# Constant bf16 products for TensorE where it waits in the front of a routed-expert kernel, and one bank for the token rows of all groups

## The chip, the core and the metric

One core of one Trainium2 chip runs the kernel. The metric is the device time of one execution in microseconds (us); the profile is one execution taken by the hardware profiler.

## What is computed

A sequence block of eight sequences of 256 tokens with 128 features goes through two layers. The first is an adapter per domain (down to 32, GELU, a matrix chosen by the domain, up to 128, residual, layer norm). The second takes layer norm, a norm over time with a style per subject, a router that gives each token its best two of eight experts, and the experts themselves:

```python
hid = relu(einsum('nd,edf->nef', h_flat, exp_w1) + exp_b1)      # 8 experts, 128 -> 512
eout = einsum('nef,efd->ned', hid, exp_w2) + exp_b2             # 512 -> 128
y = einsum('ned,ne->nd', eout, combine)                         # two experts a token, with gates
return x + y
```

## The kernel before

**The front.** The eight sequences go in four groups `g` of two (512 tokens, columns of the transposed input `xT`). For a group TensorE runs `down(g)` (L774), `combine` (L780, L781: the group's adapter matrices into bank `bA`), `residual(g)` (L788) and `up(g)` (L798) into a bank `zb`; VectorE takes the moments of both layer norms; ScalarE scales (`hn`, L415); TensorE transposes it (`transpose_hn(g)`, L809, into a bank `yb`); VectorE takes the moments over time (L596) and works out the style; ScalarE applies it (`apply_style`, `h2`, L431). Then `logits(g)` multiplies the four blocks of `h2` with the router's eight columns (L816, eight records of 8 columns) and transposes the blocks back to rows (L820, into `tb[g % 2]`); ScalarE copies these into `packed_rows` (`take_rows`, L436). VectorE chooses the two experts (`choose(g)`, L617 to L631), `ranks(g)` (L830 to L835, bf16 products with ones) counts tokens before each one, `place(g)` (L636 to L649) gives the slots, and GpSimd scatters the rows to HBM (L369, eight indirect transfers a group).

**The table.** After groups 1, 2 and 3 a part of the table of tiles is written: `table_used`, `number(n)` (L842), `table_pick`, `look_up(n)` (L846, L847), `table_out`. SyncE reads it, and fetches for each tile the expert's first weights (`wst`, L300) and its 128 rows (`xrow`, L303).

**The loop.** 39 tiles of 128 rows: `turn(j)` (transpose, L906), `first(j)` (L913), relu on ScalarE (L497), `second(j)` (L922), bias and gate on VectorE (L744, L750), scatter to `ys` (L380). At the end `ys` is read back, added to the residual and stored.

**What sets the order.** Each engine runs one list that is written out by hand, and waits on semaphores. TensorE's list of the front ends with `up(3)`, `logits(0)`, `transpose_hn(1)`, `ranks(0)`, `logits(1)`, `transpose_hn(2)`, `ranks(1)`, `number(0)`, `look_up(0)`, `logits(2)`, `transpose_hn(3)`, `ranks(2)`, `number(1)`, `look_up(1)`, `logits(3)`, `ranks(3)`, `number(2)`, `look_up(2)`; then `turn(0)`, `turn(1)` and `first(0)` open the loop. So a late instruction of this list holds back all that follow. In fp32 each product leaves two records.

Of the kernel before, what the change touches and what calls it, by code (L numbers as in the profile page):

```python
# [15 lines left out]
BF16 = mybir.dt.bfloat16  # L16
# [6 lines left out]
P = 128  # L23
B, S, D = 8, 256, 128
A, NDOM = 32, 16
NSUBJ, SE = 32, 64
E, FF = 8, 512
GB = 2
G = B // GB
N = GB * S  # L30
TI = N // P
# [50 lines left out]
def program(nc, x_t, ids, adapt, style, route, wpack, w2, out, rows, ys):  # L82
    ctx = ExitStack()
    with ctx:
        def sb(name, shape, dt=F32):
            return ctx.enter_context(nc.sbuf_tensor(name, shape, dt))

        def bank(name):
            return ctx.enter_context(nc.psum_tensor(name, [P, 512], F32))

        def sem(name):
            return ctx.enter_context(nc.semaphore(name))

        def part(tile, at, name, rows=P):
            return tile[0:rows, at[name][0]:at[name][1]]
# [12 lines left out]
        ident = part(adapt_sb, ADAPT, "ident")  # L108
# [51 lines left out]
        h2 = [sb(f"h2_{i}", [P, N]) for i in range(2)]  # L160
# [22 lines left out]
        gap_e = sb("gap_e", [P, NT])  # L183
        gap_l = sb("gap_l", [P, NT])
        oh = sb("oh", [P, NT, 2, E])
        member = sb("member", [P, NT, E], BF16)
        region_b = sb("region_b", [1, TI + 1, E], BF16)
        before_b = sb("before_b", [P, P], BF16)
# [29 lines left out]
        tb = [bank(f"tb{i}") for i in range(2)]  # L218
# [12 lines left out]
        def logit_ps(g):  # L231
            return bA[:, g * TI * E:(g + 1) * TI * E].rearrange("p (i e) -> p i e", e=E)

        def rank_ps(g):
            return bB[:, g * (TI + 1) * E:(g + 1) * (TI + 1) * E].rearrange("p (i e) -> p i e", e=E)
# [3 lines left out]
        def table_ps(n, which):  # L239
            _, t0, t1 = STAGES[n]  # L240
            return bB[0:1, 304 + which * (t1 - t0):304 + (which + 1) * (t1 - t0)]


        ld_second = sem("ld_second")
        ld_ids, ld_adapt, ld_style, ld_route = sem("ld_ids"), sem("ld_adapt"), sem("ld_style"), sem("ld_route")
        ld_xt = [sem(f"ld_xt{g}") for g in range(2)]
        zeros_done, ones_done, consts_done = sem("zeros_done"), sem("ones_done"), sem("consts_done")
        pool_link, dve_link, act_link = sem("pool_link"), sem("dve_link"), sem("act_link")
        subj_onehot, down_done, hid_done = sem("subj_onehot"), sem("down_done"), sem("hid_done")
# [12 lines left out]
        logits_done, h2t_done, rows_done = sem("logits_done"), sem("h2t_done"), sem("rows_done")  # L262
# [14 lines left out]
        def need(eng, s, value):  # L277

            if value > 0:
                eng.wait_ge(s, value)  # L280
# [105 lines left out]
        def _(act):  # L386
# [47 lines left out]
            def take_rows(g):  # L434
                act.wait_ge(h2t_done, g + 1)
                sc.activation(packed_rows[:, g * TI:(g + 1) * TI, :, 0:D],  # L436
                              tb[g % 2][:, :].rearrange("p (i d) -> p i d", d=D)[:, :, None, :].to_broadcast([P, TI, 2, D]),
                              ACT.Copy).then_inc(rows_done, 1)

            def gates(g):  # L440
# [27 lines left out]
            rstd_of(1, 1)  # L468
            rstd_of(2, 0)
            take_rows(0)  # L470
            gates(0)
            normalise(1)
            rstd_of(3, 0)
            rstd_over_time(1)
            apply_style(1)
            rstd_of(2, 1)
            take_rows(1)
            gates(1)
            normalise(2)
# [30 lines left out]
        def _(dve):  # L510
            v = nc.vector
            linked = [0]

            def link(ins):

                linked[0] += 1
                ins.then_inc(dve_link, 1)
                dve.wait_ge(dve_link, linked[0])

            dve.wait_ge(ld_ids, 16)  # L520
            link(v.tensor_copy(dom_f[:, :], ids_sb[:, 0:B]))
            link(v.tensor_scalar(dom_c[:, :], dom_f[:, :], 0.0, float(NDOM - 1), ALU.max, ALU.min))
# [245 lines left out]
        def _(pe):  # L768
            te = nc.tensor

            def down(g):
                pe.wait_ge(ld_xt[min(g, 1)], 16)
                for j in range(GB):
                    last = te.matmul(hid_ps[g][HALF * j:HALF * j + A, :], down_T, xT[:, g, j * S:(j + 1) * S],  # L774
                                     start=True, stop=True)
                last.then_inc(down_done, 1)

            def combine(g, ps):
                seqs = slice(g * GB, (g + 1) * GB)
                te.matmul(ps, w_sel[:, seqs, :].rearrange("p c k -> p (c k)"), up_rep, start=True, stop=False)  # L780
                return te.matmul(ps, rest[:, seqs, :].rearrange("p c k -> p (c k)"), up_ext, start=False, stop=True)  # L781

            def residual(g):
                pe.wait_ge(ld_xt[min(g, 1)], 16)
                need(pe, centred, TI * (g - 1))
                for c in range(GB):
                    for h in range(H):
                        te.matmul(x0_ps(g, c, h), xT[:, g, (c * H + h) * P:(c * H + h + 1) * P], ident,  # L788
                                  start=(c == 0 and h == 0), stop=False)

            def up(g):
                if g:
                    pe.wait_ge(M1_done, GB)
                else:
                    pe.wait_ge(M2_done, GB)
                pe.wait_ge(hid_done, GB * (g + 1))
                for h in range(H):
                    last = te.matmul(zb[g % 2][:, h * GB * D:(h + 1) * GB * D], hid[:, g, h * P:(h + 1) * P], M2[:, g, :],  # L798
                                     start=False, stop=(h == H - 1))
                last.then_inc(up_done, 1)  # L800

            def transpose_hn(g):
                if g < 2:
                    pe.wait_ge(hid_done, GB * G)
                else:
                    pe.wait_ge(h2_done, GB * (g - 1))
                for i in range(TI):
                    pe.wait_ge(hn_done, TI * g + i + 1)
                    last = te.transpose(yb[g % 2][:, i * P:(i + 1) * P], hn[g % 2][:, i, :], ident)  # L809
                last.then_inc(hnT_done, 1)  # L810

            def logits(g):
                pe.wait_ge(h2_done, GB * (g + 1))
                need(pe, logits_taken, g)
                for i in range(TI):
                    last = te.matmul(logit_ps(g)[:, i, :], h2[g % 2][:, i * P:(i + 1) * P], rw_sb, start=True, stop=True)  # L816
                last.then_inc(logits_done, 1)
                need(pe, rows_done, g - 1)
                for i in range(TI):
                    last = te.transpose(tb[g % 2][:, i * P:(i + 1) * P], h2[g % 2][:, i * P:(i + 1) * P], ident)  # L820
                last.then_inc(h2t_done, 1)

            def ranks(g):
                if g == 0:
                    pe.wait_ge(consts_done, 3)
                pe.wait_ge(member_done, g + 1)
                need(pe, at_done, 2 * g - 1)
                need(pe, table_done, g - 1)
                ps = rank_ps(g)
                te.matmul(ps, ones_b[0:1, :], region_b[:, :, :], start=True, stop=False)  # L830
                te.matmul(ps[:, 0:TI, :], before_b[:, :], member[:, g * TI:(g + 1) * TI, :], start=False, stop=False)
                for i in range(NT):
                    first = max(i - g * TI + 1, 0)
                    if i < (g + 1) * TI:
                        last = te.matmul(ps[:, first:, :], ones_b[:, :],  # L835
                                         member[:, i, None, :].to_broadcast([P, TI + 1 - first, E]),
                                         start=False, stop=(i == (g + 1) * TI - 1))
                last.then_inc(rank_done, 1)

            def number(n):  # L840
                pe.wait_ge(used_done, n + 1)
                te.matmul(nth_ps, before_b[:, :], used_b[n][:, :], start=True, stop=True).then_inc(nth_done, 1)  # L842

            def look_up(n):
                pe.wait_ge(pick_done, n + 1)
                te.matmul(table_ps(n, 0), q_id, pick[n][:, :], start=True, stop=True)  # L846
                te.matmul(table_ps(n, 1), q_expert, pick[n][:, :], start=True, stop=True).then_inc(table_mm, 1)  # L847

            pe.wait_ge(ld_adapt, 16)
            pe.wait_ge(oh_done, 1)  # L850
            te.matmul(v_ps, eb_sb, oh_v[:, :], start=True, stop=False)
# [18 lines left out]
            for g in range(1, G):  # L870
                last = combine(g, M_ps[1][:, (g - 1) * D:g * D])
# [10 lines left out]
            transpose_hn(0)  # L882
            residual(3)
            up(3)
            logits(0)
            transpose_hn(1)
            ranks(0)
            logits(1)
            transpose_hn(2)
            ranks(1)  # L890
            number(0)
            look_up(0)
            logits(2)
            transpose_hn(3)
            ranks(2)
            number(1)
            look_up(1)
            logits(3)
            ranks(3)
            number(2)  # L900
            look_up(2)

            def turn(j):
# [116 lines left out]
```

## Time and profile before

| | us |
|---|---|
| median of 3 runs | 168.4 (167.68 to 169.57) |
| the profiled execution | 166.77 |
| its span, first to last instruction | 164.9 |
| TensorE busy | 114.7 |
| VectorE busy | 85.2 |
| ScalarE busy | 75.0 |
| GpSimd busy | 77.1 |
| mean granted TensorE clock | 0.821 |

Busy times are sums over the span. The page also cuts the span in 40 slices of about 4.1 us with a digit for the busy share of each engine and for TensorE's granted clock (1.00 in a table is 2.4 GHz, 0.50 is 1.2 GHz). PEld is TensorE's loading of weights. "idle before it <- X" names what ended the wait; the chain of work that ended last is followed back from the last instruction.

### The profile page before, as it was taken

What the parts mean: (1) busy time and instruction counts of PE and PEld (TensorE: products, weight loads), DVE (VectorE), ACT (ScalarE), POOL (GpSimd) and SP (SyncE); (2) the same over time, 40 slices, a digit from 0 to 9 for tenths busy, and PEclk for the clock granted to TensorE, in tenths of its full rate; (3) what the DMA queues carried; (4) which work ended last, traced back from release to release, by engine and by line L of the source; (5) the groups of instructions that cost most, each with busy time, mean ns of one, the idle gap of its engine ahead of it and who ended that gap; (6) DMA issues with size and microseconds to landing.
All of it is one profiled execution on the core that took longest, in us unless ns stands there. A gap on an engine that the chain in (4) does not pass through costs nothing.

```text
span 164.9 us, 3476 instructions
## 1 busy us (share of the span) xinstructions
PE 114.7 (70%) x886; PEld 103.7 (63%) x886; DVE 85.2 (52%) x401; ACT 75.0 (45%) x234; POOL 77.1 (47%) x93
## 2 busy tenths in 40 slices
PE   0399995440640645369999999999999999991000
PEld 0165784320520535259999899999999999990000
DVE  1862988989549394732343334443344433342093
ACT  3046462653452652306665466556665556660000
POOL 8810000005766746777777645544555444555000
PEclk9999969755555555558999999999999999999655
DMA  4913900000111115982899978888878888400595
GB/s 132 318 40 68 405 38 4 0 0 16 61 56 32 48 48 137 291 282 81 216 327 253 297 237 235 252 248 240 240 222 235 246 246 246 142 15 0 167 395 201
DMA packets 18002, 27.71 MB, mean 168 GB/s; under 512 B 2985, under 2 KB 10286, under 8 KB 17856
## 3 DMA queue, kind: packets, MB, share of 16 engines
q1 hardware_dynamic: 14128, 19.84, 41.5%
q0 software_dynamic: 2272, 4.24, 7.4%
q10 hardware_dynamic: 1584, 3.42, 6.0%
q8 instruction: 8, 0.13, 0.3%
q14 instruction: 10, 0.08, 0.2%
HBM read 21.60 MB, written 6.33 MB: 169 GB/s over the span
## 4 chain that ended last, share of the span: by engine, by line
PE 62%; DVE 21%; DMA 7%; ACT 4%; issue 3%; POOLq 0%; SPq 0%; ACTq 0%; POOL 0%
PE zb L913 22%; PE yb L922 20%; DMA xT<-x_t 3%; PE bA L816 3%; PE zb L788 3%; PE tb L906 3%; PE zb L798 2%; DMA y<-ys 2%; PE yb L809 2%; DVE st L561 2%; DVE st_t L596 2%; DVE x L765 2%; ACT h L431 2%; DVE x L763 2%; DVE x L586 1%
## 5 line engine op out<-in xcount | busy, mean ns | idle before, releaser
L497 ACT ACTIVATE act<-zb,wst 128x128 f32<-128x128 f32 x156 | 44.5, 368 | 35.5 <-PE zb L913 35.4
L380 POOL DMA_INDIRECT ys<-ysb,xrow x39 | 38.3, 983 | 31.0 <-DVE ysb L750 28.6
L369 POOL DMA_INDIRECT rows<-packed_rows,slot x32 | 31.1, 971 | 41.1 <-issue 36.2
L913 PE MATMUL zb<-hT,wst 128*128 128x128 f32 x312 | 42.6, 281 | 0.7 <-ACT act L497 0.4
L922 PE MATMUL yb<-w_sb,act 128*128 x312 | 41.1, 275 | 0.0
L913 PEld LDWEIGHTS zb<-hT,wst 128*128 128x128 f32 x312 | 39.0, 196 | 1.5 <-issue 1.4
L922 PEld LDWEIGHTS yb<-w_sb,act 128*128 128x128 f32 x312 | 37.9, 192 | 0.0
L744 DVE TENSOR_TENSOR yb<-yb,wst 128x128 f32<-128x128 f32 x39 | 11.4, 292 | 42.9 <-PE yb L922 42.9
L816 PE MATMUL bA<-style_sb,h 128*128 128x8 f32 x32 | 6.7, 337 | 9.4 <-ACT h L431 9.4
L816 PEld LDWEIGHTS bA<-style_sb,h 128*128 128x128 f32 x32 | 6.3, 293 | 10.2 <-ACT h L431 10.2
L739 DVE COPY hT<-tb 128x128 f32<-128x128 f32 x39 | 11.0, 285 | 2.7 <-PE tb L906 2.5
L750 DVE TENSOR_SCALAR ysb<-yb,xrow 128x128 f32<-128x128 f32 x39 | 11.5, 296 | 1.4
L906 PE MATMUL tb<-adapt_sb,xrow 128*128 128x128 f32 x39 | 11.0, 287 | 0.2 <-issue 0.2
L809 PE MATMUL yb<-adapt_sb,hn 128*128 128x128 f32 x16 | 4.7, 407 | 5.8 <-ACT hn L415 5.8
L809 PEld LDWEIGHTS yb<-adapt_sb,hn 128*128 128x128 f32 x16 | 2.8, 184 | 7.7 <-issue 6.5
L415 ACT ACTIVATE hn<-x,nmr,rstd 128x128 f32<-128x128 f32 x16 | 6.6, 483 | 1.3 <-DVE nmr L569 1.1
L436 ACT ACTIVATE packed_rows<-tb 128x1024 f32<-128x1024 f32 x4 | 4.1, 1026 | 6.5 <-PE tb L820 6.5
L431 ACT ACTIVATE h<-yb,aff_b,aff_s 128x256 f32<-128x256 f32 x8 | 4.1, 559 | 6.0 <-DVE aff_b L612 6.0
L763 DVE TENSOR_TENSOR x<-x,y 128x512 f32<-128x512 f32 x4 | 2.8, 691 | 7.3 <-DMA y<-ys 7.3
L788 PEld LDWEIGHTS zb<-adapt_sb,xT 128*128 128x128 f32 x32 | 5.7, 261 | 1.0 <-issue 0.8
L788 PE MATMUL zb<-adapt_sb,xT 128*128 128x128 f32 x32 | 6.2, 356 | 0.0
L906 PEld LDWEIGHTS tb<-adapt_sb,xrow 128*128 128x128 f32 x39 | 5.7, 148 | 0.5 <-issue 0.4
(139 smaller groups left out, 124.4 us busy)
## 6 DMA issues: line engine op xcount, KB each, us to landing
wst<-wpack SPq DMA_DIRECT2D x39, 322.0 KB, 3.7
xrow<-rows SPq DMA_DIRECT2D x39, 65.0 KB, 3.3
w_sb<-w ACTq DMA_DIRECT2D x1, 2048.0 KB, 7.7
y<-ys SPq DMA_DIRECT2D x4, 512.0 KB, 5.1
result<-x SPq DMA_DIRECT2D x4, 256.0 KB, 2.3
xT<-x_t SPq DMA_DIRECT2D x1, 768.0 KB, 7.7
ys<-ysb,xrow POOLq DMA_INDIRECT x39, 3.7
rows<-blank ACTq DMA_DIRECT2D x8, 65.0 KB
```

Source lines behind the costliest of these rows:

```text
L369: gp.indirect_dma_start(out=rows.rearrange("q p c -> (q p) c"), out_offset=bass.IndirectOffsetOnAxis(ap=slot[:, i, k:k + 1].bitcast(U32), ...
L380: gp.indirect_dma_start(out=ys[:, :], out_offset=bass.IndirectOffsetOnAxis(ap=xrow[j % NX][:, D:D + 1].bitcast(U32), axis=0), in_=ysb[j % ...
L497: sc.activation(act_t[j % 2][:, f, :], zb[j % 2][:, f * P:(f + 1) * P], ACT.Relu, bias=b1[:, f:f + 1]).then_inc(act_a, 1)
L739: v.tensor_copy(hT[j % 2][:, :], tb[j % 2][:, 0:P]).then_inc(hT_done, 1)
L744: v.tensor_tensor(yb2[j % 2][:, :], yb[j % 2][:, 0:D], wst[j % NW][:, WPACK["b2"][0]:WPACK["b2"][1]], ALU.add)\
L750: v.tensor_scalar(ysb[j % NY][:, :], yb2[j % 2][:, :], xrow[j % NX][:, D + 1:D + 2], None, ALU.mult).then_inc(ysb_done, 1)
L788: te.matmul(x0_ps(g, c, h), xT[:, g, (c * H + h) * P:(c * H + h + 1) * P], ident, start=(c == 0 and h == 0), stop=False)
L809: last = te.transpose(yb[g % 2][:, i * P:(i + 1) * P], hn[g % 2][:, i, :], ident)
L816: last = te.matmul(logit_ps(g)[:, i, :], h2[g % 2][:, i * P:(i + 1) * P], rw_sb, start=True, stop=True)
L906: te.transpose(tb[j % 2][:, 0:P], xrow[j % NX][:, 0:D], ident).then_inc(rowT_done, 1)
L913: mm = te.matmul(zb[j % 2][:, f * P:(f + 1) * P], wst[j % NW][:, f * P:(f + 1) * P], hT[j % 2][:, :], start=True, stop=True)
L922: mm = te.matmul(yb[j % 2][:, 0:D], act_t[j % 2][:, f, :], mine[:, f, :], start=(f == 0), stop=(f == FC - 1))
```

## The change

VectorE sets a bf16 tile `warm_b` (128x512) to 1.0 as its first instruction. TensorE gets `keep_busy(n)`: n products of 512 columns of `warm_b` with its first 128 columns, into bank `tb[1]`, which nothing reads afterwards. It is called once at the head of TensorE's list, and 14 times between the steps from `up(3)` to `look_up(2)`, 105 products in all, with the counts shown. The rows of all groups go through `tb[0]`, so that `tb[1]` is free; `logits(g)` waits for `take_rows(g - 1)` instead of `take_rows(g - 2)` before its transposes.

```diff
+        warm_b = sb("warm_b", [P, FF], BF16)
...
+        warm_done = sem("warm_done")
...
             def take_rows(g):
                 act.wait_ge(h2t_done, g + 1)
                 sc.activation(packed_rows[:, g * TI:(g + 1) * TI, :, 0:D],
-                              tb[g % 2][:, :].rearrange("p (i d) -> p i d", d=D)[:, :, None, :].to_broadcast([P, TI, 2, D]),
+                              tb[0][:, :].rearrange("p (i d) -> p i d", d=D)[:, :, None, :].to_broadcast([P, TI, 2, D]),
...
+            v.memset(warm_b[:, :], 1.0).then_inc(warm_done, 1)
             dve.wait_ge(ld_ids, 16)
...
+            def keep_busy(n):
+
+                for _ in range(n):
+                    te.matmul(tb[1][:, :], warm_b[:, 0:P], warm_b[:, :], start=True, stop=True)
+
...
-                need(pe, rows_done, g - 1)
+                need(pe, rows_done, g)
                 for i in range(TI):
-                    last = te.transpose(tb[g % 2][:, i * P:(i + 1) * P], h2[g % 2][:, i * P:(i + 1) * P], ident)
+                    last = te.transpose(tb[0][:, i * P:(i + 1) * P], h2[g % 2][:, i * P:(i + 1) * P], ident)
...
+            pe.wait_ge(warm_done, 1)
+            keep_busy(13)
             pe.wait_ge(ld_adapt, 16)
...
             up(3)
+            pe.wait_ge(hid_done, 2 * GB)
+            keep_busy(9)
             logits(0)
+            keep_busy(13)
             transpose_hn(1)
             ranks(0)
+            keep_busy(20)
             logits(1)
+            keep_busy(9)
             transpose_hn(2)
             ranks(1)
+            keep_busy(4)
             number(0)
+            keep_busy(11)
             look_up(0)
+            keep_busy(6)
             logits(2)
             transpose_hn(3)
             ranks(2)
+            keep_busy(8)
             number(1)
+            keep_busy(1)
             look_up(1)
+            keep_busy(1)
             logits(3)
+            keep_busy(4)
             ranks(3)
+            keep_busy(4)
             number(2)
+            keep_busy(2)
             look_up(2)
```

## Rows read from the trace of the kernel before

**Rows 1.** The page's 40 slices: TensorE's granted clock, in tenths.

```profile
PEclk9999969755555555558999999999999999999655
```

**Rows 2.** Stretches: length; busy us (instructions) by engine; granted clock; DMA share, GB/s.

```profile
7.00:13.60 6.60, 6.60 (x26) 3.47 (x26) 3.19 (x8) 1.89 (x5) 1.59 (x7) 1.00 0.26 100
...
20.40:23.90 3.50, 3.50 (x13) 3.14 (x14) 2.92 (x20) 2.28 (x8) 0.00 (x0) 0.51 0.19 82
...
30.70:75.00 44.30, 19.75 (x128) 15.18 (x127) 29.12 (x188) 17.95 (x49) 25.34 (x26) 0.50 0.30 92
75.00:149.00 74.00, 73.52 (x652) 72.81 (x651) 29.63 (x113) 44.28 (x156) 42.11 (x43) 1.00 0.77 221
```

**Rows 3.** The chain that ended last, 10 to 25 us: start, us, what.

```profile
10.51 2.01 PE zb L788 x8
12.52 1.00 PE yb L774 x4
...
13.79 0.56 PE yb L774 x4
...
18.69 1.09 PE zb L788 x8
...
20.32 1.85 PE zb L798 x4
...
23.88 0.92 PE zb L798 x4
```

**Rows 4.** The timeline, early front: start, us, engine, line, operation, idle before it.

```profile
6.14 0.24 PE L851 MATMUL bB<-oh_v,adapt_sb 16*32 16x8 f32 x2 [6.14 <-DVE oh_v L528]
...
9.44 0.19 PEld L774 LDWEIGHTS tb<-xT,adapt_sb 128*32 128x32 f32 x4 [0.25 <-DMA xT<-x_t]
...
25.27 0.76 DVE L596 BATCH_NORM_STATS2 st_t<-yb 128x6 f32<-128x256 f32 x2 [0.50 <-PE yb L809]
```

**Rows 5.** The timeline at the first two `logits`.

```profile
29.51 1.06 PE L816 MATMUL bA<-style_sb,h 128*128 128x8 f32 x8 [2.52 <-ACT h L431]
...
31.33 1.02 ACT L436 ACTIVATE packed_rows<-tb 128x1024 f32<-128x1024 f32 x1
...
41.50 1.88 PE L816 MATMUL bA<-style_sb,h 128*128 128x8 f32 x8 [4.95 <-ACT h L431]
...
44.35 1.03 ACT L436 ACTIVATE packed_rows<-tb 128x1024 f32<-128x1024 f32 x1 [2.20 <-PE tb L820]
```

**Rows 6.** The chain, the last `ranks`, the first tiles and a later one.

```profile
68.32 0.50 PE bB L835 x16
...
72.67 2.04 PE zb L913 x8
...
74.93 1.01 PE zb L913 x8
...
82.64 0.89 PE zb L913 x8
```

**Rows 7.** The timeline: TensorE's waits ahead of four more steps.

```profile
34.65 1.53 PE L809 MATMUL yb<-adapt_sb,hn 128*128 128x128 f32 x4 [3.35 <-ACT hn L415]
...
63.95 1.88 PE L816 MATMUL bA<-style_sb,h 128*128 128x8 f32 x8 [0.41 <-ACT h L431]
...
70.30 0.19 PE L842 MATMUL bB<-used_b,before_b 128*128 128x1 bf16 x1 [1.49 <-DVE used_b L660]
71.21 0.23 PE L846 MATMUL bB<-pick,route_sb 128*1 128x22 f32 x2 [0.72 <-DVE pick L666]
```

**Rows 8.** Waits from 0 to 80 us: who for whom, us in total, times, longest.

```profile
DVE logits_sb L617 <- PE bA L816: 5.6, 3, 2.7
...
DVE dom_f L521 <- DMA ids_sb<-ids: 3.4, 1, 3.4
```

**Rows 9.** SyncE's first fetch of rows, and the page's time of such fetches to landing.

```profile
63.05 0.34 SPq L303 DMA_DIRECT2D xrow<-rows  x1
...
xrow<-rows SPq DMA_DIRECT2D x39, 65.0 KB, 3.3
```

## The prediction

> **What bounds the kernel now.** I read the 40 slices first [rows 1]. TensorE's granted clock is near full in the first slices, at half from about 31 to 75 us, and full again until 150. A table of stretches sets the work beside it [rows 2]: in the 44.3 us from 30.7 to 75.0 TensorE works 19.75 us at 0.50 (1.2 GHz), VectorE 29.12, and none is full; in the 74 us behind them TensorE works 73.52 at 1.00 (2.4 GHz). So the loop is TensorE's, at the clock that it can have, and the front is a chain that goes from engine to engine. The change can take nothing from the loop. It can only make the loop begin earlier.
>
> The chain of work shows how the two levels look. The eight records of L788 take 2.01 us at 10.5 and 1.09 us at 18.7; the four of L774 take 1.00 at 12.5 and 0.56 at 13.8 [rows 3]. The table grants 1.00 from 7.0 to 13.6 [rows 2], yet the pace there is half of what the same lines do behind it: I take it that the engine starts at half clock, that the record lacks the beginning, and that the full clock comes at about 13.6 after some 6 us of near continuous work. It falls to half once more at 20.4, behind a stretch of small products, and is back at 23.9 [rows 2]: the four records of L798 take 1.85 us in it and 0.92 after it [rows 3].
>
> **The price of a filler.** No row shows a bf16 product of 512 columns. The nearest are the sixteen of the last `ranks`, 560 columns in all (12 of 40, then 32, 24, 16 and 8), at half clock: 0.50 us [rows 6], or 0.9 ns a column, so a filler is at most 0.46 us at half clock. The other bound is a fp32 record of 256 columns: 1.85 / 4 = 0.46 at half and 0.92 / 4 = 0.23 at full clock [rows 3]. The two agree at half, so I take 0.46 and 0.23. The Trainium skill's page "TensorE: Matmul & The Clock Gate" (section "Wait — 56ns, not 53.3ns?") states 426.7 and 215.7 ns for 512 columns; by it every sum of fillers below would be 6 to 7% smaller.
>
> **Start of the kernel.** VectorE waits 3.4 us for the ids [rows 8] and TensorE has nothing before 6.14 [rows 4]; the memset is hidden in the first wait, and if it were not, an us of it would still lie ahead of 6.14. Thirteen fillers from about 1.3 us end at 7.3 if all are at half clock, and at about 6 if the full one comes on the way. What they hold back is L851 and L774 of `down(0)`. With the full clock then, `down(0)` and `combine(0)` are done early, but `down(1)` waits for the second part of `xT`, which landed at 9.44 [rows 4]. So of this stretch only what follows counts: `down(1)` 1.00 to 0.56, L788 2.01 to 1.09, `down(2)` 1.00 to 0.56, together 1.8 us up to `up(0)`. If the fall at 20.4 goes too, VectorE's wait of 0.50 us at 25.27 [rows 4] goes with it: 2.3 us at most. At worst nothing is raised and the fillers hold `down(0)` back by up to 0.9 us. Between these I go by the row nearest: the clock fell at 20.4 behind thin work, and the stretch from 6 to 9.44 becomes as thin once it runs at full clock, with a wait for a transfer in it. I expect a fall there, with `down(1)` alone at full clock: 0.5 us.
>
> **The middle.** Here the terms are on the path, since VectorE waits for L816 three times, 5.6 us in all [rows 8].
> - `logits(1)`: at full clock from the first L816 to `take_rows` 31.33 - 29.51 = 1.82 us; at half 44.35 - 41.50 = 2.85 [rows 5]. ScalarE's gates and the next `hn` follow at once: 1.0 us gained.
> - `logits(2)` and `logits(3)`: VectorE waits for the eight L816, 1.88 at half [rows 5, 7], 1.06 at full clock [rows 5]: 0.8 each.
> - `ranks`: half of 0.50 for the last [rows 6], less for the short ones: 0.3 in all.
> - The first two tiles: 2.04 + 1.01 = 3.05 us, against 2 x 0.89 = 1.78 [rows 6]: 1.25.
>
> Sum of the middle: 1.0 + 1.6 + 0.3 + 1.25 = 4.15 us if the clock is full throughout.
>
> **Do the fillers fit?** At 0.23 us: 20 take 4.6 us in the wait of 4.95 ahead of `logits(1)` [rows 5]; 13 take 3.0 in 3.35 ahead of `transpose_hn(1)`; 2 take 0.46 in 0.72 ahead of `look_up(2)` [rows 7]; the first 9 take 2.1 in 2.52 [rows 5]. They fit, and cost nothing, but with 0.3 to 0.4 us to spare: at 0.46 us they overrun, and since TensorE runs its list in order, the step behind them and all engines that wait for it are late. Ahead of `logits(3)` there is room for one filler (a wait of 0.41 [rows 7]), and one more stands ahead of `look_up(1)`; around them TensorE has only L842, L846 and eight L816 of 8 columns. That is thinner than the stretch behind which the clock fell at 20.4. So I expect a fall to half there, and `logits(3)` to gain nothing: -0.8 us. The 4, 4 and 2 fillers behind it bring dense work back, so I leave the gain of the first two tiles.
>
> **The rest.** Using `tb[0]` for all groups makes the transposes of `logits(g)` wait for `take_rows(g - 1)`; that of group 0 ends at 32.35 and `logits(1)` begins at 41.50 [rows 5]: nothing. If `take_rows` came as late as the next `logits`, its 1.0 us would show. `turn(0)` needs its rows: fetched at 63.05, in 3.3 us, so there at 66.4 [rows 9], against a `turn(0)` just before 72 us. SyncE's fetch hangs on the scatters, and these on `place`, which moves with the front; 5 us of cover are left even if it did not move, and would be used up only at a gain of 5 in the middle with nothing gained ahead of the scatters.
>
> **The sum.** 0.5 + 4.15 - 0.8 = 3.85, rounded to 3.9 us. The profiled execution (166.77, of which 164.9 are span) would become 162.9. It lies 1.6 us under the median of the runs, 168.4; the same 3.9 us from that give 164.5, and this is what I forecast.
>
> **Rivals.**
> - *Full clock everywhere.* The early 2.3 and all of the 4.15: 6.45 us, 161.95. For it: 105 dense products. Against it: the thin stretches named above. Chance 0.17.
> - *A late fall that stays.* The clock falls before `logits(3)` and is not back for the first tiles; the fillers of 4, 4 and 2 take twice their time. Gone are 1.25, and the overrun: 4 take 1.84 us in a wait of 1.49 ahead of `number(2)` and 2 take 0.92 in 0.72 [rows 7], 0.55 together, and those ahead of `ranks(3)` add between nothing and 0.9, say 0.6. 3.9 - 1.25 - 1.15 = 1.5, 166.9. Before, the clock took until 75.0 to come back though TensorE was dense from 72.7 on [rows 2, 6]. Chance 0.14.
> - *Clock up, but not on the path.* VectorE's and ScalarE's own work absorbs all but the first tiles: 168.4 - 1.25 = 167.1. VectorE is busy two thirds of the stretch [rows 2], which speaks for it; its 5.6 us of waits for L816 [rows 8] speak against. [...] Chance 0.10.
> - *Fillers at half clock.* Place: the 13 ahead of `transpose_hn(1)` and the 20 ahead of `logits(1)`. If the clock falls behind the eight L816 of `logits(0)`, as it did at 30.7 [rows 2], they take 6.0 and 9.2 us in 3.35 and 4.95 [rows 5, 7]: 6.9 us late. This decides once more than 3.9 us are lost, that is, about 17 fillers at 0.46 beyond their room. Then 168.4 - 3.9 + 6.9 = 171.4. Against it: nine fillers stand ahead of `logits(0)`, and dense work raised the clock three times in the trace. Chance 0.09, with the case that constant operands do not raise the clock at all.
>
> **Chances and range.** The forecast has the remaining 0.50. A measurement of this kernel tells about 1% from no change, 1.7 us. Faster by more: 0.50 + 0.17 + half of the late fall, 0.74. Within 1%: the other half and the hidden case, 0.17. Slower: 0.09. For 8 in 10 the range reaches down to the full clock everywhere with 0.5 for the spread of the runs, 161.4, and up past the hidden case to 167.6; left out are the overrun and the lower edge. The forecast's own range, with the early term anywhere from -0.9 to 1.8 and the fall of 0.8 or not, is 162.4 to 165.9.
>
> **What would show it.** The first L774 and L788 at 0.56 and 1.09 us instead of 1.0 and 2.0; a granted clock near 1.00 from 24 to about 55 us, with a half before the loop; L816 at 1.06 in `logits(1)` and `logits(2)`; the first L913 of the loop near 70 us at 0.9 to 1.1 for eight; the loop at 1.9 us a tile as before. I am wrong if fillers run at 0.46 us with a wait of VectorE or ScalarE for TensorE behind them, if the waits for L816 fade and the loop still begins near 72, or if `turn(0)` waits for rows.

## The result

The changed kernel takes 162.38 us in the median (160.72 to 163.06), the kernel before 168.99 in the same comparison: a ratio of 0.960, with a 95% interval of 0.950 to 0.971. That is 6.6 us or 4.0% less; I had forecast 164.5, 3.9 us less. In three later comparisons the kernel before had medians of 167.6, 167.7 and 168.3 us, so the gain may be anything from 5 to 6.6 us. Executions more than 1.5% above the fastest of their kernel are left out of all ratios and medians here. The profiled execution took 163.06 us with a span of 161.1, so in the two profiles the difference is 3.7 us, smaller than in the medians: the profiled execution of before lies under all the runs of its comparison, that of after is the slowest of its four.

`keep_busy` is called 14 times in all: once at the head of TensorE's list and 13 times between the steps, not 14 times there.

The granted clock of the changed kernel in the page's 40 slices, and its fillers among the page's groups (line, engine, operation, count; busy us, mean ns of one; idle before; 5 of the 105 records are missing in this trace):

```profile
PEclk9999879999999999999999999999999999999555
...
L777 PE MATMUL tb<-warm_b 128*128 128x512 bf16 x100 | 26.1, 400 | 1.7 <-DVE warm_b L522 1.5
```

The long row of fives of [rows 1] is gone. By stretch (length; busy us and instructions of PE, PEld, DVE, ACT, POOL; granted clock; DMA share, GB/s):

```profile
9.70:18.60 8.90, 8.74 (x56) 6.30 (x56) 6.54 (x26) 5.55 (x11) 1.02 (x3) 1.00 0.55 201
18.60:22.10 3.50, 3.50 (x13) 3.12 (x14) 2.88 (x21) 2.10 (x8) 0.00 (x0) 0.51 0.22 91
22.10:66.00 43.90, 35.72 (x232) 19.70 (x236) 34.13 (x214) 20.56 (x57) 21.62 (x23) 1.00 0.20 59
66.00:82.00 16.00, 14.20 (x117) 13.25 (x117) 5.37 (x21) 7.88 (x28) 12.34 (x13) 1.00 0.93 265
82.00:145.00 63.00, 62.31 (x549) 61.23 (x547) 25.32 (x98) 36.63 (x129) 33.49 (x35) 1.00 0.78 216
```

Where before had 44.3 us at 0.50 [rows 2], after has 43.9 us at 1.00. The short fall that lay at 20.4 to 23.9 is still there, 1.8 us earlier. From 82 to 145 us TensorE is busy 62.31 of 63, nearly as it was in the loop of before; but in the 16 us ahead of that it is busy 14.20, with the DMA engines at 0.93.

The chain of work gives the places. Start, us, what; L796, L806, L824 and L937 are L788, L798, L816 and L913 of before:

```profile
10.32 1.09 PE zb L796 x8
...
18.70 2.00 PE zb L806 x4
...
39.69 1.06 PE bA L824 x8
...
51.98 1.07 PE bA L824 x8
...
59.58 1.07 PE bA L824 x8
...
67.20 1.13 PE zb L937 x8
...
68.44 0.89 PE zb L937 x8
```

Against before, `logits(1)` begins 1.8 us earlier (39.69 against 41.50), `logits(3)` 4.4 (59.58 against 63.95), the loop 5.5 (67.20 against 72.67), and since its first two tiles now run at full clock, the end of the second `first` comes at 69.33 against 75.94: 6.6 us gained in the front [rows 5, 6, 7]. The span ends only 3.8 us earlier. What took the rest back stands in the same chain, some tiles into the loop:

```profile
70.72 0.33 SPq L302
71.23 1.31 SPq L305
72.58 0.47 SPq L297
73.22 0.33 SPq L302
73.73 5.46 DMA xrow<-rows
79.24 0.33 PE tb L930
...
87.28 4.87 DMA xrow<-rows
92.19 0.33 PE tb L930
```

The chain leaves TensorE: `turn` at 79.24 waits for its rows, which SyncE issued at 73.73, behind the weights of 73.22 (L302), and which took 5.46 us to land, against 3.3 in the page of before [rows 9]. SyncE had been let go at 70.6 by the first tile's end. At 92.19 the same happens again, six tiles later. The loop's last sixteen `second` records begin at 142.80 and in before at 147.00, 4.2 us apart: of 6.6 us, 2.4 were lost between, in these two profiles. TensorE's waits from 66 to 150 us show less than that as waits for rows:

```profile
PEld zb L937 <- issue: 2.6, 7, 0.6
PEld tb L930 <- DMA xrow<-rows: 1.1, 3, 0.6
```

The 2.6 us are time in which the profile shows nothing that TensorE waits for; in before they are 1.4, and there is no wait for rows.

### The profile page after: what moved, and what is told of

Read it like the earlier page. It is cut to its first block, busy times and chain, and to the rows that moved or that the text cites. A ratio compares the mean times of both kernels' runs of the same rounds, so it can differ in the third digit from the quotient of the medians.

```text
span 161.1 us, 3682 instructions
## 1 busy us (share of the span) xinstructions
PE 130.9 (81%) x986; PEld 106.2 (66%) x991; DVE 85.1 (53%) x402; ACT 74.9 (47%) x234; POOL 77.4 (48%) x93
## 4 chain that ended last, share of the span: by engine, by line
PE 48%; DVE 22%; DMA 15%; ACT 5%; SPq 4%; issue 4%; POOLq 0%; POOL 0%
PE zb L937 18%; PE yb L946 17%; DMA xrow<-rows 6%; DMA xT<-x_t 5%; DMA y<-ys 3%; PE zb L806 2%; PE tb L930 2%; PE zb L796 2%; ACT hn L417 2%; DVE st L564 2%; PE bA L824 2%; DVE st_t L599 2%; DVE x L768 2%; ACT h L433 2%; DVE x L766 2%
## 5 line engine op out<-in xcount | busy, mean ns | idle before, releaser
L937 PE MATMUL zb<-hT,wst 128*128 128x128 f32 x312 | 41.7, 277 | 1.3 <-ACT act L499 0.4
L937 PEld LDWEIGHTS zb<-hT,wst 128*128 128x128 f32 x312 | 37.9, 192 | 2.6 <-issue 2.6
L777 PE MATMUL tb<-warm_b 128*128 128x512 bf16 x100 | 26.1, 400 | 1.7 <-DVE warm_b L522 1.5
L777 PEld LDWEIGHTS tb<-warm_b 128*128 128x128 bf16 x105 | 10.1, 101 | 12.4 <-issue 2.4
L824 PEld LDWEIGHTS bA<-style_sb,h 128*128 128x128 f32 x32 | 3.9, 191 | 3.2 <-ACT h L433 3.2
L824 PE MATMUL bA<-style_sb,h 128*128 128x8 f32 x32 | 4.2, 259 | 1.4 <-ACT h L433 1.4
L796 PEld LDWEIGHTS zb<-adapt_sb,xT 128*128 128x128 f32 x32 | 4.9, 227 | 0.6 <-issue 0.4
L806 PE MATMUL zb<-M,hid 128*128 128x256 f32 x16 | 5.3, 459 | 0.0
```

The lines of the kernel that those rows point to most:

```text
L777: te.matmul(tb[1][:, :], warm_b[:, 0:P], warm_b[:, :], start=True, stop=True)
L937: mm = te.matmul(zb[j % 2][:, f * P:(f + 1) * P], wst[j % NW][:, f * P:(f + 1) * P], hT[j % 2][:, :], start=True, stop=True)
```

## The experiments

**Only the bank and the memset.** All calls are taken out of the changed kernel.

```diff
-            keep_busy(13)
...
-            keep_busy(2)
```

> The changed kernel with every filler taken out: memset, its semaphore and the one bank for all rows stay. Theory (only the fillers act): as the kernel before, 168 to 170 us, clock at half from about 31 to 75 us, first L913-type product of the loop at 72 to 73 us. Rival (the bank or the memset moves something): more than 1 us away from the kernel before, with a wait of TensorE for ScalarE's take_rows ahead of the transposes of the logits.

Ratio to the kernel before 1.003 (0.996 to 1.009), median 167.8. The long half clock, from the ninth to the eighteenth slice, is that of before. So one bank for the rows of all groups and the memset change the time by less than 1%; the gain is the fillers'.

**Only the head, only the rest.** One kernel keeps the first 13 fillers, the other all but these.

> Only the 13 fillers at the head of TensorE's list; none after up(3). Theory (terms add up): the gain of the early part alone, up(0) done 1.6 us earlier as in the changed kernel, the middle at half clock as before: 166.5 to 168 us, loop from about 71 us. Rival (the early gain is lost in the middle, since VectorE and ScalarE wait elsewhere): 168.5 to 169.5.

> The fillers after up(3) stay, the 13 at the head are taken out. Theory: the middle's 4.2 us without the early 1.6; the loop begins 1.6 us later than in the changed kernel, 68.8 us, and as it stalls less for rows some of it comes back: 163 to 164 us. Rival (the head is what keeps the clock up later): clock at half in the middle, 167 to 169.

The head alone: ratio 0.994 (0.989 to 0.999), median 166.5; in its profile, an execution of 168.68 us, the loop begins at 72.84, later than I expected. All but the head: 0.980 (0.962 to 0.998), median 163.8, and the loop begins at 68.91, as expected. From the medians the head is worth 167.8 - 166.5 = 1.3 us without the rest and 163.8 - 162.4 = 1.4 us with it, and the rest 166.5 - 162.4 = 4.1 us with the head and 167.8 - 163.8 = 4.0 without it. As far as the wide intervals tell, the terms add up, and neither needs the other.

**Busy, but not with wide products.** Each filler becomes six products of 8 columns.

```diff
-                for _ in range(n):
-                    te.matmul(tb[1][:, :], warm_b[:, 0:P], warm_b[:, :], start=True, stop=True)
+                for _ in range(6 * n):
+                    te.matmul(tb[1][:, 0:E], warm_b[:, 0:P], warm_b[:, 0:E], start=True, stop=True)
```

> Each filler of 512 columns is replaced by six of 8 columns, which take TensorE about as long. Theory (the gain is the clock's): the clock stands at half from about 31 us to 75 as in the kernel before and the time is 167 to 170 us. Rival (TensorE only has to be kept from waiting, as its first instruction after a wait is slow): as the changed kernel, 161 to 164.

Ratio 1.003 (0.998 to 1.008), median 168.1. Its timeline ahead of and at `logits(1)`:

```profile
37.27 3.34 PE L777 MATMUL tb<-warm_b 128*128 128x8 bf16 x120
42.35 1.88 PE L824 MATMUL bA<-style_sb,h 128*128 128x8 f32 x8 [1.74 <-ACT h L433]
```

Six narrow products take 3.34 / 20 = 0.17 us, a little less than a filler at full clock, and the wait ahead of `logits(1)` is 1.74 us where it was 4.95 [rows 5]. The stretch from 31 to 74 us, with the columns of the stretches above:

```profile
31.00:74.00 43.00, 31.57 (x621) 27.77 (x622) 29.60 (x191) 17.73 (x49) 23.83 (x25) 0.52 0.29 88
```

TensorE was busy 31.57 of 43 us, much more than the 19.75 of 44.3 before [rows 2], and yet the clock stood at 0.52, `logits(1)` took its 1.88 us, and nothing was gained. So what the fillers bring is the clock, not a TensorE that is kept from waiting.

**Without the late fillers.** The last six calls (8, 1, 1, 4, 4, 2) are taken out.

> The fillers from ranks(2) on (8, 1, 1, 4, 4, 2) are taken out, the rest stays. Theory (these few hold the clock): it falls to half by 62 us, logits(3) and the first tiles run at half, loop 1 us later and its second tile 2 us later than in the changed kernel: 163.5 to 165. Rival (the thin stretch carries over by itself, the late fillers do nothing): 162 to 163.

Ratio 0.973 (0.961 to 0.984), median 162.9, below the range that I had given. Its stretches:

```profile
22.00:57.00 35.00, 27.78 (x169) 15.13 (x169) 28.68 (x176) 17.98 (x51) 15.74 (x16) 0.98 0.10 32
57.00:72.00 15.00, 9.64 (x62) 8.35 (x63) 6.56 (x44) 4.08 (x12) 11.07 (x12) 0.50 0.70 208
```

And its timeline from `logits(3)` to the loop's second tile:

```profile
58.87 1.87 PE L824 MATMUL bA<-style_sb,h 128*128 128x8 f32 x8 [0.41 <-ACT h L433]
...
67.61 2.05 PE L931 MATMUL zb<-hT,wst 128*128 128x128 f32 x8 [0.26 <-DVE hT L742]
...
69.66 1.92 PE L931 MATMUL zb<-hT,wst 128*128 128x128 f32 x8
71.37 1.65 PE L940 MATMUL yb<-w_sb,act 128*128 x8
```

As expected, the clock has fallen by 57 us and is back soon after 72; `logits(3)` and two tiles run at half. The first `second` begins at 71.37, 2.2 us after the 69.17 of the changed kernel. But the whole kernel is only 0.5 us longer in the medians, or 2.1 by the two ratios, whose intervals overlap, and its profiled span, 161.0, is that of the changed kernel: behind 72 us TensorE has no wait for rows. The late fillers make the loop begin early, and in these two profiles the loop gave that back.

**Rows four tiles ahead.** To try the late rows as the cause, the rows of a tile are fetched four tiles ahead of its weights, from 16 buffers; each of the two fetches reads the tile's numbers from the table itself.

```diff
-NW, NX, NY = 6, 12, 12
+NW, NX, NY = 6, 16, 16
+AHEAD = 4
...
+            def fetch_rows(j):
+                which, _ = numbers(j)
...
+            def fetch(j):
+                _, expert = numbers(j)
```

> The changed kernel with the rows of a tile fetched four tiles ahead of its weights instead of behind them, and 16 row and result buffers in place of 12. Theory (the loop now begins so early that the fetch of rows, issued three tiles ahead, lands too late: 2.4 us of the gain are lost there): waits of TensorE for rows vanish, 160 to 161 us. Rival (the transfers themselves are the limit at the loop's begin): the wait moves to the weights and the time stays within 0.7 us of the changed kernel's 162.4.

A miss: ratio 1.021 (1.003 to 1.039), median 170.81, 8 us above the changed kernel. Its waits from 60 to 150 us (us in total, times, longest):

```profile
PEld zb L952 <- DMA wst<-wpack: 10.3, 19, 2.7
PE zb L952 <- DMA wst<-wpack: 5.6, 10, 2.5
```

And a piece of its chain:

```profile
65.06 0.47 SPq L298
...
65.70 0.33 SPq L307
...
66.07 0.47 SPq L298
...
66.71 0.33 SPq L312
```

The wait for rows is gone, but TensorE waits for weights, and these for SyncE: with a read of the table of 0.47 us (L298) ahead of each transfer, SyncE issues one a microsecond, two for a tile, while TensorE takes a tile in 1.9 us. The edit had its own cost, so it says nothing about the rows.

**Rows three tiles ahead, one read.** The same with the numbers read once and kept in registers, and with a lead of three tiles in place of four.

```diff
+                of_tile[j] = nc.s_assert_within(expert, 0, E - 1, skip_runtime_bounds_check_because=IN_RANGE)
...
-                sp.dma_start(wst[j % NW][:, :], wpack[bass.ds(expert, 1)].rearrange("o p c -> p (o c)")).then_inc(ld_w[j % NW], 16)
+                sp.dma_start(wst[j % NW][:, :], wpack[bass.ds(of_tile[j], 1)].rearrange("o p c -> p (o c)")).then_inc(ld_w[j % NW], 16)
```

> Rows three tiles ahead of the weights, 16 row and result buffers, the tile's numbers read once and kept in registers, so that SyncE has no second read of 0.47 us a number pair. Theory (it was SyncE's second read that made the run with rows four tiles ahead slow, since it issued a transfer only every 1.0 us): waits for weights of that run vanish, 160 to 161.5 us. Rival (rows that go ahead push the weights back): over 164 us, waits of TensorE for weights.

Ratio 0.967 (0.960 to 0.975), median 161.4. The waits for weights are down to this, and there is none for rows:

```profile
PEld zb L945 <- DMA wst<-wpack: 1.1, 2, 0.6
PE zb L945 <- DMA wst<-wpack: 0.6, 2, 0.4
```

With SyncE's chain above, this speaks for the second read as the cause of the other's loss; the shorter lead was not tried alone. Against the changed kernel nothing is clearly gained: the median is 0.9 us lower, at the upper end of the range that I had given, but the ratio is higher and the intervals overlap. Whether the rows now push the weights back, as the small wait suggests, is not settled.

**Rows first.** SyncE issues a tile's rows ahead of its wait for a free weight buffer and ahead of its weights. Buffers and instructions are those of the changed kernel.

```diff
-                need(sp, yb2_done, j - NW + 1)
-                sp.dma_start(wst[j % NW][:, :], ...).then_inc(ld_w[j % NW], 16)
                 need(sp, ysb_done, j - NX + 1)
                 need(sp, sent[j % NX], 16 * (j // NX))
                 sp.dma_start(xrow[j % NX][:, :], ...).then_inc(ld_row[j % NX], 16)
+                need(sp, yb2_done, j - NW + 1)
+                sp.dma_start(wst[j % NW][:, :], ...).then_inc(ld_w[j % NW], 16)
```

> The changed kernel; SyncE issues a tile's rows ahead of its wait for a free weight buffer and ahead of its weights, and nothing else changes: no more instructions, rows come one tile earlier. Theory (the 2.4 us lost at the loop's begin are waits for rows issued too late): waits for rows gone or under 0.5 us, 160.5 to 161.5 us. Rival (transfers are the limit there, or the wait goes to the weights): 162 to 163 us.

> Rows first with all fillers once more, beside the two others: 159 to 160 us, and a profile with waits for rows under 0.5 us if the theory of late rows holds; over 1 us if the transfers are the limit that remains.

Ratio 0.952 (0.946 to 0.959) and 0.944 (0.936 to 0.953), medians 159.4 and 159.5: 2.9 us below the changed kernel's median (1.3 and 2.6 by the ratios), a little better than expected, and the fastest kernel here. All nine executions behind these medians are faster than the fastest of the changed kernel. The second profile, of an execution of 160.14 us, has no wait of TensorE for a transfer from 60 to 150 us. The first, of one of 161.87 us, still has one:

```profile
PEld tb L930 <- DMA xrow<-rows: 1.1, 1, 1.1
```

In the second, the median time of rows to landing in the page is hardly other than the 3.4 of the changed kernel's page:

```profile
xrow<-rows SPq DMA_DIRECT2D x39, 65.0 KB, 3.5
```

What moved is the issue: the rows for which the changed kernel waits at 79.24, those of the eighth tile, are issued at 72.31, 4.7 us behind the start of the loop's first `first`, where it was 73.73 and 6.5 us. So the loss was in when the rows were issued. The edit takes them out from behind a wait and out from behind 322 KB of weights; which of the two counts is not told apart.

**Is that gain there without the fillers?** The same edit in the kernel before, and in the one without the late fillers.

> The kernel before, without fillers, with SyncE issuing a tile's rows ahead of its wait for a weight buffer and ahead of its weights. Theory (late rows are a loss that comes with the earlier loop): at most 1 us under the kernel before, 167 to 168.5 us. Rival (the order was a loss of its own all along): 3 us less, 164.5 to 165.5.

> Rows first, and the fillers from ranks(2) on taken out. Theory (without rows first, the 2.2 us that the late fillers gain at the loop's second tile are lost again to late rows, so that taking them out cost only 0.5 us; with rows first they are kept): 161 to 162 us, 1.5 to 2.2 above the 159.4 of rows first with all fillers. Rival (the late fillers are worth nothing either way): 159 to 160.

Without fillers: ratio 0.990 (0.977 to 1.003), median 166.3 of three executions. The interval reaches from no gain to 3.9 us, so it holds my theory's case and the rival's, and it does not decide between them. Without the late ones: 0.964 (0.949 to 0.978), from two executions, 161.43 and 163.76 us. Against the 159.5 of the run beside it the late fillers are worth about 3 us in the medians and by the ratios, more than the 1.5 to 2.2 that I expected; without the new order it was 0.5 to 2.1. With the new order all four executions with them are faster than both without, so they pay there. That they pay more than without it is not shown.

**A fall with fillers in it.** The second profile of rows first shows what I had set up as a rival. Three stretches ahead of the loop:

```profile
55.00:59.00 4.00, 2.95 (x25) 1.10 (x20) 3.48 (x22) 1.61 (x4) 2.09 (x4) 1.00 0.10 33
59.00:62.50 3.50, 3.48 (x16) 2.58 (x16) 1.89 (x18) 1.05 (x2) 2.86 (x3) 0.58 0.73 186
62.50:66.80 4.30, 4.18 (x31) 1.41 (x29) 1.96 (x13) 0.48 (x3) 3.11 (x4) 0.55 0.97 289
```

And a piece of its chain behind them:

```profile
63.89 1.73 PE tb L777 x4
65.61 0.00 PE bB L850
65.62 0.87 PE tb L777 x2
```

Here the clock did fall, between 59 and 62.5 us, for most of the time up to 66.8, and the fillers, 1.73 / 4 = 0.43 us each, are on the chain: `number(2)` and `look_up(2)` wait for them. From `logits(3)` (59.02) to the loop (67.61) it takes 8.6 us, against 7.6 in the profile of the changed kernel (59.58 to 67.20): 1.0 us lost, by the fillers and by `logits(3)` and `ranks(3)` at half clock together. In the profile of all but the head the clock stood at 0.55 from 61.5 to 65.3 us, and 8.1 us went by between the same two places. In the second profile of rows first the clock was back for the loop's first tile, 1.13 us for eight records. That run, 160.14 us, is the slowest of its four.

## Why the prediction was right, and where not

- **The bound and the mechanism.** Right: the loop was left as it was, the front became shorter by its clock. Shown by the narrow fillers, which kept TensorE busy and left the long half clock and the time where they were, and by the kernel without fillers.
- **The price of a filler.** Estimated at 0.46 and 0.23 us. In the changed kernel eleven take 2.54 us with the last one's length of 0.38: 10 steps in 2.16, 0.216 us; at half clock, in the second profile of rows first, 0.43. The Trainium skill's page "TensorE: Matmul & The Clock Gate" (section "Wait — 56ns, not 53.3ns?") has 215.7 and 426.7 ns, and these traces agree with it; my own prices were 6 to 7% too high.

```profile
29.28 2.97 PE L777 MATMUL tb<-warm_b 128*128 128x512 bf16 x13
33.02 1.39 PE L817 MATMUL yb<-adapt_sb,hn 128*128 128x128 f32 x4 [0.77 <-ACT hn L417]
...
46.98 2.54 PE L777 MATMUL tb<-warm_b 128*128 128x512 bf16 x11
```

- **Do they fit?** Right: behind the 13 fillers TensorE still waits 0.77 us for `hn`, where it waited 3.35 [rows 7].
- **The early term.** Sized at 0.5, measured 1.6: the moments of `x0` begin at 14.14 us in after and at 15.76 in before, and the head is worth 1.3 to 1.4 in the medians. The step that failed is the fall that I put between 6 and 13 us. In the changed kernel's profile it did not come; the clock stayed full until 18.6 [stretches above] and fell at the place where it fell before. It is not excluded: in the first profile of rows first the clock stood at 0.50 from 9.8 to 13.2 us, L796's eight took 2.08 us, and the moments of `x0` began at 15.81. Nor does the later fall come each time: it is in before, but not in the profile of the kernel without fillers. Upper bound and its reason were right: `down(1)` waited for `xT`, which landed at 9.65, and behind it all ran at the pace that I had listed, L788's eight at 1.09 us. The 0.50 us wait of VectorE behind the short fall [rows 4] is still there, at 0.45.
- **The middle.** Right in its terms: L816's eight took 1.06 or 1.07 us in all of `logits(1)` to `logits(3)`, and from the early 1.6 to the 6.6 at the second tile 5.0 us were gained, against the 4.15 of the sum. `logits(1)` is the term that I sized short: `hn` of group 2 begins at 43.05 against 46.13, 3.1 us earlier, 1.3 more than `logits(1)` itself, where I had 1.0.
- **The fall before `logits(3)`.** Wrong in the changed kernel's profile: L824 took 1.07 us there. It came in the second profile with rows first and in that of all but the head, and in the profiles of both kernels without the late fillers. I had called one filler on either side of `look_up(1)` too few; they and the eight ahead of `number(1)` sufficed in the profiled run of the changed kernel.
- **The rest.** Here a step is missing. I had checked the rows of tile 0 and found 5 us of cover, and that was right: `turn(0)` did not wait. I had not asked the same of the tiles behind, whose rows are issued only when a weight buffer comes free, three tiles ahead of their `turn`. In the changed kernel's profile the loop ran into its own fetch, and took 2.4 us longer than in the profile of before. That the late issue costs time is shown by rows first, which gives 2.9 us in the medians. That it does so because the loop now begins earlier is not shown. The profile of before has no wait for rows, but that of the kernel without fillers (an execution of 170.86 us) has this one, with a loop that begins at 73.26:

```profile
PEld tb L916 <- DMA xrow<-rows: 1.3, 2, 0.7
```

And in the kernel before rows first may give up to 3.9 us, or nothing. The order may have been a loss all along.
- **The sum.** It came out near, 3.9 against 3.7 us in the profiles, because two errors cancel: 2.7 us too little in the front, 2.4 us in the loop not counted. That part is luck. By the medians, 5 to 6.6 us, the gain is larger, and the case nearest to what happened is the rival of the full clock everywhere.
- **The other rivals.** That VectorE hides the gain fell: 4.0% here, with an interval from 2.9 to 5.0%, where it allowed 1.25 us. The fillers that overrun at half clock occur, ahead of the loop and not in the middle, at 1.0 us or less and not at 6.9. The 17 fillers of that rival are 3.9 us only if each is 0.23 us longer than it should be; of whole fillers at 0.46 us, eight or nine are enough.

## What to carry to other kernels

Where an engine's clock follows its work, look for a long stretch at the low clock with short, dependent steps in it, and price those steps at both levels; fillers belong in the waits, sized at the high clock with room to spare, since at the low one they take twice as long and hold back what stands behind them. When a stage ends earlier, check not only the first transfer of the next stage but the lead of every later one: a fetch that waits for a buffer ahead of it in its queue keeps its lead in tiles, not in time. A change that seems worth little because the next stage gives it back is worth trying again with that stage mended. And one profile is one execution: before a wait or a fall of the clock is put down to a change, look whether it also comes without the change.

## What the runs showed of the hardware

- TensorE can be busy for most of a stretch and still be granted the half clock: 31.57 of 43 us with the narrow fillers, at 0.52.
- The clock can fall in one execution and stay full in another at the same place of the same list: from 9.8 to 13.2 us the two profiles of rows first, one and the same kernel, have 0.50 and 1.00 (L796's eight in 2.08 and 1.16 us).
- Reading two numbers of the table into SyncE's registers takes 0.47 us, and issuing a transfer 0.33; most often that is hidden, but two such reads a tile were enough to make SyncE the bound of the loop.
- An issue on SyncE's queue, 0.33 us as a rule, took 1.31 at 71.23 us in the changed kernel, while the DMA engines were at 0.82 to 0.87. What held it back is not shown.
